# Toeplitz filter pieces of a decoder layer: channel-interleaved words against one run of 64 words per channel

## What was changed

The host splits the filter arrays channel by channel (PIECE is 1) where it split them by groups of eight, so a channel's 191 padded taps are neighbours in memory. A piece still has eight channels (BATCHED). Its transfer takes, for each partition, eight runs of 64 words in place of one run of 512, and the buffer is laid out as (channel, output token) in place of (output token, channel). The other edits only rename PIECE to BATCHED where a piece is meant.

```diff
-PIECE = 8
+PIECE = 1
 NPIECE = D // PIECE
+BATCHED = 8
+N_BATCHED = D // BATCHED
...
-        TOEP = 2 * DK * PIECE
-        toep = [arena[:, WL + i * TOEP:WL + (i + 1) * TOEP].rearrange("p (f c) -> p f c", c=PIECE) for i in range(TOEP_BUFS)]
+        TOEP = 2 * DK * BATCHED
+        toep = [arena[:, WL + i * TOEP:WL + (i + 1) * TOEP].rearrange("p (g f c) -> p g f c", g=BATCHED // PIECE, c=PIECE) for i in range(TOEP_BUFS)]
...
-                src = dr[("toep_w", "toep_l")[f]][piece]
+                src = dr[("toep_w", "toep_l")[f]][piece * BATCHED // PIECE]
 
-                src = bass.AP(src.tensor, src.offset, [[PIECE, P], [1, DK * PIECE]])
-                sp.dma_start(toep[i][:, f * DK:(f + 1) * DK, :].rearrange("p f c -> p (f c)"), src).then_inc(toep_in[i], 16)
+                src = bass.AP(src.tensor, src.offset, [[PIECE, P], [(P - 1 + DK) * PIECE, BATCHED // PIECE], [1, DK * PIECE]])
+                sp.dma_start(toep[i][:, :, f * DK:(f + 1) * DK, :].rearrange("p g f c -> p g (f c)"), src).then_inc(toep_in[i], 16)
...
-                    for c in range(PIECE):
+                    for c in range(BATCHED):
                         i = mm(fir_bank(n)[32 * (c % 4):32 * (c % 4) + 32, (c // 4) * P:(c // 4 + 1) * P],
-                               A2["v_piece"][:, n % 2, c, :], toep[n % TOEP_BUFS][:, :, c], start=True, stop=True)
+                               A2["v_piece"][:, n % 2, c, :], toep[n % TOEP_BUFS][:, c // PIECE, :, c % PIECE], start=True, stop=True)
```

More of the change, by code:

```diff
@@ L282, in layer @@
             "S": (2, KT, P), "ss": (32,), "ks": (16,), "C": (16,), "root": (TT, H), "rn": (2, 2 * TT, H), "th": (16,),
-            "v_piece": (2, PIECE, B * NJ), "fir_s": (4, DK)},
+            "v_piece": (2, BATCHED, B * NJ), "fir_s": (4, DK)},
             at=WL + TOEP_BUFS * TOEP)
@@ L669, in layer @@
         OPENING = 8
-        FIRST_OF, LAST_LEVELS = (8, 14, 20, 29, NPIECE), range(25, 29)
+        FIRST_OF, LAST_LEVELS = (8, 14, 20, 29, N_BATCHED), range(25, 29)
         pieces_of = lambda b: range(FIRST_OF[b], LAST_LEVELS[0] if b == B - 2 else FIRST_OF[b + 1])
@@ L730, in next_toep @@
                 def next_toep(piece):
-                    if piece + TOEP_BUFS < NPIECE:
+                    if piece + TOEP_BUFS < N_BATCHED:
                         sp.wait_ge(s2["fir_mm"].sem, piece + 1)
@@ L752, in _ @@
                         next_toep(n)
-                sp.wait_ge(s2["fir_mm"].sem, NPIECE - TOEP_BUFS + 1)
+                sp.wait_ge(s2["fir_mm"].sem, N_BATCHED - TOEP_BUFS + 1)
                 sp.dma_start(g1x_w, dr["g1x_wT"].rearrange("(k p) n -> p k n", p=P)).then_inc(g1x_in.sem, 16)
-                sp.wait_ge(s2["fir_mm"].sem, NPIECE - TOEP_BUFS + 2)
+                sp.wait_ge(s2["fir_mm"].sem, N_BATCHED - TOEP_BUFS + 2)
                 load_turned_rows(sp, 0)
-                sp.wait_ge(s2["fir_mm"].sem, NPIECE)
+                sp.wait_ge(s2["fir_mm"].sem, N_BATCHED)
                 for n in ("dft", "idft"):
@@ L822, in to_tokens @@
                         pe.wait_ge(s2["fir_out"].sem, n - 1)
-                    for c4 in range(PIECE // 4):
+                    for c4 in range(BATCHED // 4):
                         for f in range(2):
@@ L1147, in square @@
                     else:
-                        act.wait_ge(s2["fir_out"].sem, (k + 1) * (NPIECE // H))
+                        act.wait_ge(s2["fir_out"].sem, (k + 1) * (N_BATCHED // H))
                     if j == 7:
@@ L1179, in tokens_out @@
                     act.wait_ge(s2["turn_mm"].sem, n + 1)
-                    nc.scalar.copy(filtered[:, :, :, n * PIECE:(n + 1) * PIECE].rearrange("p f t c -> p f c t"),
-                                   tok_bank(n)[:, D:2 * D].rearrange("p (f c t) -> p f c t", f=2, c=PIECE))\
+                    nc.scalar.copy(filtered[:, :, :, n * BATCHED:(n + 1) * BATCHED].rearrange("p f t c -> p f c t"),
+                                   tok_bank(n)[:, D:2 * D].rearrange("p (f c t) -> p f c t", f=2, c=BATCHED))\
                         .then_inc(s2["fir_out"].sem, 1)
@@ L1405, in job_rows @@
                     else:
-                        dve.wait_ge(s2["fir_out"].sem, (k + 1) * (NPIECE // H))
+                        dve.wait_ge(s2["fir_out"].sem, (k + 1) * (N_BATCHED // H))
                     return rows_of_job(j)
@@ L1558, in copy_piece @@
                     g.tensor_copy(A2["v_piece"][:, n % 2, :, :].rearrange("p c (t two) -> p t two c", two=2),
-                                  v_win[:, :, :, n * PIECE:(n + 1) * PIECE].rearrange("p two t c -> p t two c")).then_inc(s2["v_copied"].sem, 1)
+                                  v_win[:, :, :, n * BATCHED:(n + 1) * BATCHED].rearrange("p two t c -> p t two c")).then_inc(s2["v_copied"].sem, 1)
                 def k_root(b):
```

## What the kernel has to compute

```python
def fir(x, filt):
    y = _dwconv_causal(x.reshape(b, Ll, H * DV), filt.reshape(H * DV, -1))
    return y.reshape(b, Ll, H, DV)
short, long_, wide = (fir(v, fir_s), fir(v, fir_l), fir(v, fir_wd))
# their mean, root mean square and largest magnitude per head feed the gate, and then:
o = w_ctx[..., 0:1] * short + w_ctx[..., 1:2] * long_ + w_ctx[..., 2:3] * wide + w_ctx[..., 3:4] * delta_out + w_val * v
```

## Where the time went without the edit

| | us |
|---|---|
| median of 3 runs | 603.6 (602.58 to 607.3) |
| the profiled execution | 605.33 |
| its span | 603.5 |
| PE (TensorE) busy in the span | 534.4 (89%), mean granted clock 0.964 |
| DVE (VectorE) busy | 448.0 (74%) |
| ACT (ScalarE) busy | 260.6 (43%) |
| POOL (GpSimd) busy | 121.7 (20%) |
| PE busy from 150 to 200 us, recurrences among them | 46.6 of 50 |
| filter products, L810 | 35.7 busy, 60.1 to 308 |

### Profiler output for the unedited kernel

How to read it: one execution, slowest core, us unless ns; L and a number is a source line. 1 busy time by engine, 2 the same in 40 slices (tenths; PEclk the granted TensorE clock), 3 DMA queues, 4 the chain that set the end, 5 groups by cost and what they waited for, 6 DMA issues and landing times. The chain is left out here.

```text
span 603.5 us, 16615 instructions
## 1 busy us (share of the span) xinstructions
PE 534.4 (89%) x7294; PEld 406.0 (67%) x7294; DVE 448.0 (74%) x870; ACT 260.6 (43%) x478; POOL 121.7 (20%) x110
## 2 busy tenths in 40 slices
PE   8876889998999899989788988799999799998993
PEld 4554566767676767677664444478878678787883
DVE  3985867876787678777467799984886968758774
ACT  3665554442444244424245456434333244364441
POOL 1001450071006100611202022205570001000000
PEclk9898979999999999999799998989999999999998
DMA  7600630151015100603153201142000000001102
GB/s 204 241 2 1 202 114 4 38 175 40 3 38 176 39 5 2 206 8 109 37 175 113 69 3 35 36 174 61 27 1 1 1 2 0 1 1 36 35 2 70
DMA packets 26807, 37.48 MB, mean 62 GB/s; under 512 B 4657, under 2 KB 13874, under 8 KB 26735
## 3 DMA queue, kind: packets, MB, share of 16 engines
q1 hardware_dynamic: 26463, 36.16, 18.4%
q10 hardware_dynamic: 272, 0.26, 0.1%
HBM read 34.31 MB, written 2.10 MB: 60 GB/s over the span
## 5 line engine op out<-in xcount | busy, mean ns | idle before, releaser
L320 DVE SCALAR_TENSOR_TENSOR arena<-bank,conv_w,arena 128x511 f32<-128x511 f32 (+2 forms) x72 | 53.2, 746 | 13.8 <-ACT arena L488 10.5
L1558 POOL COPY arena<-v_win 128x256 f32<-128x256 f32 x32 | 20.3, 662 | 166.5 <-PE bank L810 166.5
L1225 ACT COPY arena<-bank 128x512 f32<-128x512 f32 x40 | 21.6, 589 | 45.2 <-PE bank L936 45.2
L810 PE MATMUL bank<-arena 128*32 128x128 f32 x512 | 35.7, 409 | 5.0 <-ACT arena L1175 3.2
L1869 PE MATMUL bank<-v_win,arena 128*128 128x256 f32 x160 | 37.7, 382 | 0.6 <-ACT arena L2125 0.6
L2125 ACT COPY arena<-bank 128x512 f32<-128x512 f32 x38 | 21.6, 583 | 38.2 <-PE bank L1869 28.5
L1180 ACT COPY arena<-bank 128x256 f32<-128x256 f32 x32 | 19.4, 606 | 42.1 <-PE bank L827 42.1
L1869 PEld LDWEIGHTS bank<-v_win,arena 128*128 128x128 f32 x160 | 30.0, 190 | 5.3 <-ACT arena L2125 1.0
L723 PE MATMUL bank<-arena 128*128 128x512 f32 x64 | 31.2, 607 | 0.9 <-PEq L726 0.9
L921 PE MATMUL bank<-arena 64*64 64x32 f32 x1280 | 24.4, 224 | 7.5 <-DVE arena L1447 2.7
L921 PEld LDWEIGHTS bank<-arena 64*64 64x64 f32 x1280 | 21.7, 138 | 10.3 <-DVE arena L1447 6.1
(11 more groups left out here) (306 smaller groups left out, 1411.8 us busy)
## 6 DMA issues: line engine op xcount, KB each, us to landing
arena<-in_toep_w SPq DMA_DIRECT2D x32, 256.0 KB, 3.0
arena<-in_toep_l SPq DMA_DIRECT2D x32, 256.0 KB, 3.7
arena<-in_xT SPq DMA_DIRECT2D x12, 512.0 KB, 4.6
arena<-in_x SPq DMA_DIRECT2D x4, 512.0 KB, 4.2
out<-arena SPq DMA_DIRECT2D x4, 512.0 KB, 2.9
arena<-in_ctx SPq DMA_DIRECT2D x3, 512.0 KB, 3.9
v_win<-in_w_gateT SPq DMA_DIRECT2D x1, 768.0 KB, 5.1
v_win<-in_w_upT SPq DMA_DIRECT2D x1, 768.0 KB, 6.6
```

Source lines behind the costliest of these rows:

```text
L320: return nc.vector.scalar_tensor_tensor(out=acc[:, j:L], in0=src[:, 0:L - j], scalar=conv_w[:, m, CONV_K - 1 - j:CONV_K - j], in1=acc[:, j:L],
L810: i = mm(fir_bank(n)[32 * (c % 4):32 * (c % 4) + 32, (c // 4) * P:(c // 4 + 1) * P], A2["v_piece"][:, n % 2, c, :], toep[n % TOEP_BUFS][:, ...
L1225: nc.scalar.copy(A2["XT"][:, 2 * th:2 * th + 2, :, :], turn_bank(th)[:].rearrange("p (t e c) -> p t e c", t=2, e=2)).then_inc(s2["xt_out"] ...
L1558: g.tensor_copy(A2["v_piece"][:, n % 2, :, :].rearrange("p c (t two) -> p t two c", two=2), v_win[:, :, :, n * PIECE:(n + 1) * PIECE].rear ...
```

## Expected

TensorE was taken as the busiest engine while filter pieces run: 0.46 us a piece, 14.7 us over 32, about 60% or 9 us reaching the end, transfers hidden or costing about 1 us, giving 595 us, range 588 to 605.

## Timing with the edit

The kernel now needs 1.1% less time.

The changed kernel takes 597.1 us (median of 8 runs, 595.2 to 600.8) where the kernel before, beside it, takes 603.8 (8 runs, 602.2 to 607.3). The ratio is 0.9893, 95% interval 0.9866 to 0.992: 4.8 to 8.1 us are gone. Every ratio here is taken over the fast runs alone and is therefore not exactly the quotient of the two medians beside it.

What follows compares the result with a forecast made beforehand.

Steps and rivals of the forecast that it cites:

- The size per piece: TensorE's sixteen passes of a filter piece: 1.11 us falls to the head sums' 0.65, saving 0.46 a piece, 14.7 over 32.
- The transfers: Filter piece loads: 2,048 runs of 256 bytes at some 25 ns, about 3.2 us a piece; just hidden or about 1 us.
- The warned way to the other side: Piece transfers: short runs cost 60 ns, 7.7 us a piece; opening waits about 17 us, end near 615; slower by over 1%: 0.13.
- The share that reaches the end: Of the 14.7 us saved on TensorE over 32 pieces, about 60%, so 9 us, shortens the kernel.
- the gain is over 1%: Whole kernel: faster by over 1%, given a chance of 0.65.
- The wait that the prediction did name: TensorE waits for ScalarE's copies in the opening, already 0.68 us in one place between updates; shorter products meet it sooner.

## Afterwards

### Why the prediction was right, and where a term was off

**The main cause.** The kernel gained 6.7 us (603.8 to 597.1, ratio 0.9893, interval 0.9866 to 0.992) because each product of a filter piece now moves words that lie next to each other. One pass fell from 412 to 273 ns and a piece's sixteen from 1.11 to 0.64 us, and some of the pieces stand on the path that sets the end. With the old transfers kept and only the read made dense, the kernel took 597.2 us against 604.3 beside it. With the new transfers kept and only the read put back to a step of 32 bytes, it took 602.0, a ratio of 0.9985 whose interval holds 1.

**The size per piece.** The prediction took the pass of the head sums, of the same shape, as what a dense read would cost, and so 0.46 us a piece. Measured: 0.47. That step held.

**The transfers.** The prediction priced a short run at some 25 ns, a piece at about 3.2 us, and found that hidden or nearly so. Measured: 21.3 ns a packet from 60 to 90 us, so 2,048 of them take 2.7 us on sixteen engines. No product waited for a transfer by the trace. The warned way to the other side, 60 ns a run and 615 us, did not come.

**The share that reaches the end.** The prediction said 60% of 14.7 us, so 9 us, without counting it piece by piece. Measured: 6.7 us of 15 (32 x 0.47), 45%; even the upper end of the interval, 8.1 us, is below the 9. This term was over-sized. The time came out 2 us from the forecast of 595 us all the same, and as no count stood behind the 60%, that is partly luck; that the gain is over 1% is not settled either, as the interval reaches 0.992. In fact what a piece gives depends on what stands behind it, from almost nothing to all of its 0.47 us:

- In the stretch from the first recurrence to the last inverse, with 17 pieces and the clock full throughout, 151.28 us became 146.92: 4.36 us of 8.0.
- The first two pieces of each of the first three recurrences give 0.1 to 0.2 us together, of 0.94. Behind the first stands a product that needs ScalarE's squares, and its wait grew from none to 0.58 us; behind the second stands one that needs VectorE's copy of the norms, and its wait grew from 0.23 to 0.91 us. The prediction did not name these two.
- In each of these recurrences the third piece gives 0.47 to 0.49 us, the fourth 0.31, the fifth 0.22 or 0.23, and the sixth, where there is one, 0.47. Behind the fourth, in the first recurrence, the next update stands at 128.45 us for VectorE's product with the block masks (127.98 to 128.39 us), which itself began only as a reduction of 1.21 us ended. What the fifth loses was not traced.
- The wait that the prediction did name, for ScalarE's copy of the filter products, has two sides. Between updates it stood at 0.66 us before and 0.65 after the change in the first recurrence, so it took nothing. In the opening it came as forecast: behind the last two pieces TensorE waits 0.36 and 0.35 us for that copy where it did not wait before, and the distance between those pieces fell only from 1.65 to 1.62 us.
- With the step of 32 bytes put back in the first two pieces of those three recurrences and in the eight pieces of the opening, the kernel took 596.3 us against 602.3 of the kernel before (ratio 0.991), and the stretch 146.66 us. With only those fourteen made dense it took 602.2 us (ratio 0.9993), and the stretch 151.24. So the other eighteen carry the gain as far as these runs tell; eleven of them lie in the stretch and give, by their starts, 4.0 of its 4.4 us, where they are 5.2 us shorter. For the eight of the opening the proof is weaker: they lie outside the stretch, the clocks of the profiles differ there, and the interval of the last ratio (0.995 to 1.0036) leaves room for 3 us.
- Outside the stretch 2.3 us are left by the medians. From 270.60 to 293.73 us in the kernel before, with the four pieces of the last inverse and the clock at 1.00 in both profiles, the changed kernel's lead grows from 5.83 to 6.69 us: 0.86 us of 1.9. Behind that the clocks of the two profiles differ, and what the last three pieces and the opening give of the remaining 1.5 us stays open.

**Why the spans differ by 9.0 us and the medians by 6.7.** The clock took part in the profiled pair. From 20 to 30 us, before any piece is multiplied, the kernel before was granted 0.83 and the other seven profiles 1.00; the two timelines agree up to 21.75 us and lie 1.2 us apart at 31.48. From 57.0 to 58.2 us the kernel before was granted 0.50 where the changed one had 1.00 for the same products, and behind them they lie 1.6 us apart (58.04 and 56.42 us). Behind the last inverse a group of 32 products that the change does not touch (L975, L977) took 3.67 us at 294.34 us in the one, with a clock of 0.54 from 294 to 299 us, and 2.09 us at 287.66 us in the other, with 1.00. The clock falls at other places from run to run; the stretch with a clock of 1.00 in all eight profiles shows the effect without it.

### What to carry to other kernels

Look at the step between the words that a float32 product moves: in this kernel 4 and 8 bytes cost 273 and 277 ns a pass, 16 and 32 bytes 407 and 412 ns. Pay for the denser layout in the transfer, if the transfers have slack: eight times as many runs, of 256 bytes, cost 1.5 times the engine time and nothing of the kernel's that these runs can show. Count a saving on the busiest engine piece by piece, by what stands behind each one: where the next product would wait after the saving for another engine whose work does not come sooner, the piece gives only what is left before that wait, here 0.1 to 0.2 us of 0.94 for two pieces.

### What was not expected of the hardware

The price of the step is a threshold and lies lower than thought. A step of 16 bytes (603.4 us, ratio 0.9993) costs as much as one of 32, and one of 8 bytes costs 4 ns a pass. The Trainium skill (SBUF — State Buffer, Specifications) speaks of lines of 16 bytes that want at least two hits each for the full rate. By that a step of 8 bytes, with two words in a line, is free, and one of 16, with one word, is not; the traces agree. The same page (Door 1: The DMA port swizzle) says that four float32 words can be strided for free. Taken as a step of four words, 16 bytes, this does not hold here: the pass took 407 ns, and the measurement decides.

The weight loads of the pieces moved a little as well, from a median of 128 ns to 110 ns, though what they load is unchanged; with the step of 16 bytes it was 127 ns, with 8 bytes 108 ns, and with the new transfers and the old step of 32 bytes 128 ns again. They follow the step of the products.

Putting 2.8 us of TensorE work back into the first two pieces of each of the first three recurrences (and 3.8 us into the opening) made the stretch 0.26 us shorter (146.66 against 146.92 us). The timelines show where the put-back time is taken up, though not why it turns into a gain: behind the fourth piece TensorE came 0.27 us later (127.94 against 127.67 us), but its next update waits for the VectorE product that ended at 128.49 against 128.39 us, so that only 0.1 us is left of it. No run here tests the rest.
